# The first chunk of a macaron block: normalisation on VectorE, another order of loads and memsets

### Which function is being tuned?

```python
x = x + 0.5 * ffn(layernorm(x), w_gate, w_up, w_down)
x = x + attention(layernorm(x), Wq, Wk, Wv, memory, memory_norm, memory_weight)
x = x + 0.5 * ffn(layernorm(x), w_gate, w_up, w_down)

def ffn(x, w_gate, w_up, w_down):      # integer weights, 384 hidden columns, times 1/127
    h = silu(x @ w_gate.T) * (x @ w_up.T)
    return h @ w_down.T
# attention: softmax(q k / sqrt(8)) v * (1 - w) + memory read * w,   w = sigmoid(memory_weight)
# layernorm: (x - mean) / sqrt(var + 1e-5)
```

### What was edited?

For the first chunk alone VectorE normalises with mean and scale (`tensor_scalar`: subtract, multiply), and ScalarE's part is skipped. The weights get two semaphores: VectorE casts gate and up ahead of that normalisation and the down weights later, and the loads of the second chunk and of the down weights are issued by SyncE once gate and up have landed. GpSimd sets the identity first, calls the power once on constants, and sets `v_all` later, with the other two large memsets. The mixing weights' exponentials and their arithmetic stand ahead of the first stage's loop. The warm-up has 18 calls instead of 14.

```diff
@@ sync
             load_n(0, 0)
-            load_n(0, 1)
             sp.dma_start(mw[:, :], bass.AP(memory_weight.tensor, memory_weight.offset, [[0, P], [1, 1]])
                          ).then_inc(mw_loaded, 16)
+            sp.wait_ge(up_loaded, 16 * 2)
+            load_n(0, 1)
+            sp.dma_start(w_int[:, 2, :].rearrange("p (k d) -> p k d", k=KH),
+                         wd_t.rearrange("(k p) d -> p k d", p=P)).then_inc(down_loaded, 16)
             load_r(0, 0)
@@ gpsimd
             def constant_rows():
+                pool.memset(v_all[:, :, :], 1.0).then_inc(ones_set, 1)
                 pool.memset(q_op[:, :, :].bitcast(f32), 0.0).then_inc(op_set, 1)
...
-            pool.memset(neg_half[:, :], -0.5)
-            pool.memset(neg_one[:, :], -1.0)
-            pool.memset(neg_16[:, :, :], -1.0)
-            pool.memset(mem_s[:, :], 0.0).then_inc(zeroed, 1)
             pool.memset(ident[:, :], 0.0)
...
+            pool.memset(neg_half[:, :], -0.5)
+            pool.memset(rstd[:, 1, 0, :], 1.0)
+            pool.memset(neg_one[:, :], -1.0)
+            pool.memset(neg_16[:, :, :], -1.0).then_inc(pow_set, 1)
+            pool.wait_ge(pow_set, 1)
+            pool.tensor_tensor(rstd[:, 1, 1, :], rstd[:, 1, 0, :], neg_half[:, :], ALU.pow).then_inc(pow_set, 1)
+            pool.wait_ge(pow_set, 2)
+            pool.memset(mem_s[:, :], 0.0).then_inc(zeroed, 1)
...
-            pool.memset(v_all[:, :, :], 1.0).then_inc(ones_set, 1)
             chunk_loop(pool, phase1)
@@ scalar
             for n, w in enumerate((wg_t, wu_t)):
-                act.dma_start(w_int[:, n, :], w).then_inc(w_loaded, 16)
-            act.dma_start(w_int[:, 2, :].rearrange("p (k d) -> p k d", k=KH),
-                          wd_t.rearrange("(k p) d -> p k d", p=P)).then_inc(w_loaded, 16)
+                act.dma_start(w_int[:, n, :], w).then_inc(up_loaded, 16)
+            act.wait_ge(mw_loaded, 16)
+            act.activation(mix[:, 0:1], mw[:, :], ACT.Exp, scale=-1.0)
+            act.activation(mix[:, 1:2], mw[:, :], ACT.Exp).then_inc(mw_exp, 1)
...
             def ffn_normalise(f, pair, h, tiles=range(TPC)):
+                if f is f1 and isinstance(pair, int) and 2 * pair + h == 0:
+                    return
@@ vector
             ffn_moments(f1, 0, 0)
+            dve.wait_ge(up_loaded, 16 * 2)
+            dve.tensor_copy(w_f[:, 0:2, :], w_int[:, 0:2, :]).then_inc(w_cast, 1)
+            dve.wait_ge(f1.root, 2)
+            for m in range(TPC):
+                step = dve.tensor_scalar(x_hat[:, 0, m, :], x_n[:, 0, m, :], mv[:, 0, m, 0:1], rstd[:, 0, 1, m:m + 1],
+                                         ALU.subtract, ALU.mult)
+            step.then_inc(f1.xhat, 1)
             ffn_moments(f1, 0, 1)
-            dve.wait_ge(w_loaded, 16 * 3)
-            dve.tensor_copy(w_f[:, :, :], w_int[:, :, :]).then_inc(w_cast, 1)
+            dve.wait_ge(down_loaded, 16)
+            dve.tensor_copy(w_f[:, 2, :], w_int[:, 2, :]).then_inc(w_cast, 1)
+            mixing_weights()
@@ tensor
             def ffn_down(f, pair, h):
+                if f is f1 and isinstance(pair, int) and 2 * pair + h == 0:
+                    pe.wait_ge(w_cast, 2)
...
-            stay_warm(14, pv_b)
+            stay_warm(18, pv_b)
```

More of the change, by code:

```diff
@@ L142, in build @@
         xn_in, xr_in = [sem("xn_in0"), sem("xn_in1")], [sem("xr_in0"), sem("xr_in1")]
-        w_loaded = sem("w_loaded")
+        up_loaded, down_loaded = sem("up_loaded"), sem("down_loaded")
         mem_loaded, mw_loaded = sem("mem_loaded"), sem("mw_loaded")
         zeroed, ones_set, ident_set, op_set = sem("zeroed"), sem("ones_set"), sem("ident_set"), sem("op_set")
+        pow_set = sem("pow_set")
         w_cast, mw_exp, mix_step = sem("w_cast"), sem("mw_exp"), sem("mix_step")
@@ L582, in phase1 @@
             def phase1(pair, h):
[L583 to L586, removed]
                 do(lambda *c: ffn_tanh(f1, *c, 1), pair, h, 0)
@@ L784, in phase1 @@
             def phase1(pair, h):
-                if isinstance(pair, int) and 2 * pair + h == 0:
-                    mixing_weights()
                 do(proj_elu, pair, h, -2)
```

### What does the profiler show before the change?

One profiled execution on the slowest core, in us unless ns is written; L12 is line 12 of the kernel. 1 busy time (PEld: TensorE's weight loads), 2 busy tenths in 40 slices (PEclk: granted clock), 3 DMA queues, 4 the chain that ended last, 5 costly groups with the idle time before them and its releaser, 6 DMA issues.

```text
span 866.7 us, 18068 instructions
## 1 busy us (share of the span) xinstructions
PE 844.9 (97%) x7020; PEld 373.9 (43%) x7020; DVE 764.1 (88%) x967; ACT 646.4 (75%) x1251; POOL 246.4 (28%) x561
## 2 busy tenths in 40 slices
PE   7999978999999999999999999999999999999997
PEld 4666644333333333333333333333333333334655
DVE  2788789999999999999999999999999999932675
ACT  3566521788888888888888888888888888987442
POOL 6334221022222333222222222233322233323320
PEclk8999975899999999999999999999999999999999
DMA  3133221011100000000001011001000000000011
GB/s 107 41 107 121 97 106 39 6 29 33 37 31 30 27 28 27 28 27 28 27 27 36 31 34 31 28 27 28 27 28 28 26 28 28 2 2 2 25 37 36
DMA packets 32824, 32.26 MB, mean 37 GB/s; under 512 B 11432, under 2 KB 26600, under 8 KB 32744
## 3 DMA queue, kind: packets, MB, share of 16 engines
q1 hardware_dynamic: 32056, 30.58, 11.4%
q10 hardware_dynamic: 688, 0.59, 0.2%
HBM read 21.73 MB, written 8.39 MB: 35 GB/s over the span
## 4 chain that ended last, share of the span: by engine, by line
PE 95%; DVE 2%; ACT 1%; DMA 0%; POOL 0%; issue 0%; DVEq 0%; ACTq 0%
PE read_b L984 33%; PE bank L971 27%; PE read_b L971 12%; PE wide L875 5%; PE bank L886 5%; PE wide L876 5%; PE wide L936 4%; DVE m_neg L756 1%; PE read_b L900 1%; PE bank L864 1%; PE bank L906 1%; PE read_b L914 1%; PE bank L893 1%; PE read_b L902 0%; DMA x_n<-x 0%; ACT xn_hat L530 0%
## 5 line engine op out<-in xcount | busy, mean ns | idle before, releaser
L756 DVE TENSOR_REDUCE m_neg<-wide 128x1 f32<-128x1024 f32 x512 | 611.6, 1216 | 13.3 <-PE wide L936 12.1
L608 ACT ACTIVATE probs<-bank 128x512 f32<-128x512 f32 x704 | 398.9, 596 | 71.3 <-PE bank L971 33.2
L936 PE MATMUL wide<-k_op,q_op 60*128 60x512 f32 x1024 | 386.0, 462 | 5.4 <-DVE m_neg L756 5.4
L984 PE MATMUL read_b<-probs,v 128*32 128x256 f32 x4096 | 321.2, 391 | 0.1
L971 PE MATMUL bank<-q_op,k_op 64*128 64x512 f32 x704 | 293.0, 451 | 0.0
L608 ACT ACTIVATE probs<-read_b 128x512 f32<-128x512 f32 x320 | 190.4, 595 | 43.2 <-PE read_b L971 29.9
L971 PEld LDWEIGHTS bank<-q_op,k_op 64*128 64x128 f32 x704 | 120.6, 185 | 148.5 <-ACT probs L608 122.0
L936 PEld LDWEIGHTS wide<-k_op,q_op 60*128 60x128 f32 x1024 | 157.5, 190 | 24.7 <-DVE m_neg L756 21.9
L984 PEld LDWEIGHTS read_b<-probs,v 128*32 128x32 f32 x4096 | 84.2, 108 | 170.6 <-ACT probs L608 131.7
L971 PE MATMUL read_b<-q_op,k_op 64*128 64x512 f32 x320 | 143.2, 448 | 0.0
L462 POOL TENSOR_TENSOR r_sum<-o_s,neg 128x16 f32<-128x16 f32 x32 | 93.3, 2915 | 23.2 <-DVE o_s L782 23.2
(11 more groups left out here) (86 smaller groups left out, 423.6 us busy)
## 6 DMA issues: line engine op xcount, KB each, us to landing
q_op<-q_spill SPq DMA_DIRECT2D x64, 128.0 KB
k_op<-k_spill SPq DMA_DIRECT2D x128, 64.0 KB
q_spill<-q_p SPq DMA_DIRECT2D x8, 512.0 KB
q_op<-m_rows SPq DMA_DIRECT2D x248, 4.0 KB
x_n<-x SPq DMA_DIRECT2D x8, 256.0 KB, 3.0
x_r<-x SPq DMA_DIRECT2D x8, 256.0 KB, 3.5
k_spill<-k_p SPq DMA_DIRECT2D x8, 256.0 KB
out<-out_c SPq DMA_DIRECT2D x8, 256.0 KB, 2.3
```

The lines of the kernel that those rows point to most:

```text
L608: act.activation(probs[:, i % 2, g, 4 * half:4 * half + 4, :].rearrange("p t s -> p (t s)"), t_b[(4 * i + q) % 3][:, :], ACT.Exp, scale=SM ...
L756: dve.tensor_reduce(m_neg[:, par, g, st:st + 1], wide[g][:, :], AX.X, ALU.max, negate=True).then_inc(a_used, 1)
L936: i = mm(wide[g][:, 512 * half:512 * half + 512], q_op[rows, slot, P * st:P * st + P], k_op[rows, slot, 512 * half:512 * half + 512], star ...
L984: m = mm(pv_b[VPAD * b:VPAD * b + VPAD, CH // 2 * g:CH // 2 * g + CH // 2], v9[:, par, i, :], probs[:, i % 2, g, :, SQ * b:SQ * b + SQ], s ...
```

### What were the times without the change?

| what | value |
|---|---|
| median of 3 runs | 868.66 us (866.8 to 869.21) |
| profiled execution, own time | 868.52 us |
| its span | 866.7 us |
| TensorE matmul busy | 844.9 us (97%) |
| VectorE busy | 764.1 us (88%) |
| ScalarE busy | 646.4 us (75%) |
| GpSimd busy | 246.4 us (28%) |
| mean granted TensorE clock | 0.974 of full speed |
| VectorE, one product of 128x512 (L674) | 687 ns |
| ScalarE, one normalisation of 128x128 (L530) | 488 ns |
| GpSimd, power for the first and the second chunk (L407) | 1.54 and 1.04 us |

### Did it help?

New time over old: 0.9952, so close to no change.

The changed kernel took 863.83 us (863.75 to 865.0, 6 runs) against 868.47 us for the kernel before beside it. The ratio is 0.9952 with a 95% interval of 0.9942 to 0.9963, which is 3.2 to 5.0 us less. The profiled execution's span went from 866.7 to 862.0 us.

The account below looks back on a forecast made before the run. It took the first 20 us as what changes, TensorE running almost gapless afterwards, so gains reach the end; 1.4 + 0.65 + 2.45 - 0.7 = 3.8 us gave 864.8 us, range 862.4 to 867.4.

Parts of the forecast that it names:

- a sum of 3.8 us: Ahead of the first chunk's down product: 1.4 + 0.65 + 2.45 - 0.7 = 3.8 us gained.
- The clock: First transposes and three matmul pairs: if TensorE stays at 2.4 GHz, they gain 0.65 and 2.45 us.
- The four more warm-up calls: TensorE's warm-up: 18 calls starting 0.25 us earlier end between 8.3 and 9.3 us, leaving hardly a gap before the transposes.
- The power: First chunk's power on GpSimd: 1.55 us against the second chunk's 1.04; the early call should pay that 0.5.
- The normalisation: First chunk: four VectorE passes, at most 0.25 us each, replace ScalarE's 1.65; x_hat ready near 8.6 instead of 10.28 us.
- a product that drops out: GpSimd's product behind the first chunk's power is no longer needed, saving 0.20 us.
- The costs: Two waits, some 0.4 us for the third hidden block and about 0.3 for the third chunk's scale, take off 0.7 us.
- the third hidden block's wait for the first one's product on VectorE: In the first chunk, the third hidden block waits some 0.4 us for the first block's product.
- the third chunk's scale: On GpSimd, three large memsets, 9 us in one row, hold this scale up by about 0.3 us.

### Why was the prediction right?

It forecast 864.8 us by a sum of 3.8 us gained on the chain ahead of the first chunk's down product. The profiled executions show 3.69 us there, and the measured time is 863.83 us. The main cause of the outcome is that TensorE kept its clock at 2.4 GHz over the idle time ahead of the first transposes. From the normalised chunk to the down product that brings 2.24 of the 3.69 us: 2.9 us from faster matmuls, less 0.67 us that TensorE then loses waiting for VectorE. The other 1.45 us are the earlier normalised chunk, which is also what shortened the idle time.

- **The clock.** The forecast was that a short gap ahead of the transposes leaves the granted clock at 2.4 GHz, and that transposes and the first three matmul pairs fall from 1.12, 2.04, 1.71 and 1.53 us to about 0.45, 1.1, 0.86 and 0.86. It was right. The gap went from 2.41 to 0.75 us, the first two pairs take 1.10 and 0.87 us, and the first four together 3.68 us instead of 6.14. The transposes came to 0.66, not 0.45 us: they take 0.45 where TensorE runs into them without a gap. With a warm-up of 24 calls and nothing else changed, the kernel before has these durations too and took 866.19 us instead of 868.58. The changed kernel with a warm-up of only 6 calls, a gap of 3.63 us and the clock at 1.2 GHz, took 867.24 us and needed 12.92 us from the normalised chunk to the down product, as the kernel before did (12.91), where the changed kernel needs 10.67. The Trainium skill, "TensorE: Matmul & The Clock Gate", section "What's actually happening", says that the throttled level is the default and that activity releases it; the traces agree, with 0.50 behind the long gaps and 1.00 behind the short ones.
- **The four more warm-up calls.** The forecast counted on 18 calls that end between 8.3 and 9.3 us; they ended at 8.14. But they did not decide: with 14 calls the changed kernel took 864.42 us, its gap was 0.83 us and its clock held. In these runs the shorter gap came from the earlier normalised chunk. The warm-up's own duration varies: the same 36 matmuls took 6.06 us in one execution and 7.01 us in another.
- **The power.** The step that failed was that the early call on constants "should pay that 0.5". The power did fall from 1.54 to 1.04 us, but without the early call it takes 1.05, and the down product starts at 19.49 instead of 19.50 us. It was not long for being the first call, so this term of the sum came out right by luck, through some other part of the change. What remains is an explanation by overlap, argued from the rows and not tested alone: in the kernel before, VectorE cast the weights from 7.55 to 8.28 us, while the power ran from 6.78 to 8.32; in the changed kernel the cast runs from 5.79 to 6.32, and the GpSimd addition under it takes 0.44 us instead of 0.23. VectorE's moments of the second chunk overlapped the long power too. Their first step, from 6.35 to 7.22, hardly explains it, as the addition and the product that GpSimd ran beside it took their usual 0.23 and 0.20 us; their second, from 7.26 to 7.64, no run separates from the cast. The other 23 powers of that kernel take 1.04 us. The Trainium skill, "GPSIMD Engine Reference", section "1. Specifications", says that GpSimd shares its SBUF interfaces with VectorE and contends with those VectorE instructions that run in a two-port mode or read two inputs from SBUF; these rows fit that, but no run shows whether the cast is such an instruction.
- **The normalisation.** The normalised chunk was expected near 8.6 us and came at 8.83. The sum did not go by that 8.6, which would be 1.7 us earlier, but by 1.4: 0.5 from the power, 0.20 from a product that drops out, 0.65 from VectorE's passes. Measured were 1.45, with other parts. VectorE's four passes take 1.11 us, 0.28 each, where the estimate was at most 0.25 each; the addition under the cast takes 0.21 more. On the other side the sum left out that the chunk's load lands earlier, so that the moments start at 4.58 instead of 4.93 us. In the five profiled kernels with the new order of loads they start at 4.31 to 4.58, in the two with the old order at 4.80 and 4.93; that fewer loads run beside it is the likely reason, not tested alone. As one account: 0.35 from the load, 0.50 from the power, less 0.21 for the addition, and 0.81 from the power's end to the normalised chunk make 1.45. With ScalarE normalising in the changed kernel, that last stretch took 1.96 us instead of 1.15.
- **The costs.** The forecast took off 0.7 us: 0.4 for the third hidden block's wait for the first one's product on VectorE, 0.3 for the third chunk's scale, held up on GpSimd by three memsets in one row. TensorE did idle 0.41 us for the third block, but the first matmul pair behind that idle time took 1.12 instead of 0.86 us, so the wait cost 0.67. The memsets cost nothing: GpSimd's scale for the third chunk starts at 20.87, with its moments done near 20.6, but TensorE needs that chunk only at 25.61 us, and there it is still 3.69 us ahead of the kernel before (29.30). That the two costs add up to the 0.7 of the forecast is luck.
- **What came on top.** Behind the first stage the profiled execution wins about 1 us more. Between VectorE's scaling of the memory read for the second-last chunk and for the last one lie 12.38 us instead of 13.34, with the clock at the full level for the last memory product. The changed kernel with 14 warm-up calls has the same instructions there and took 13.66. This goes with the timing of the clock, and differs between executions: the times of the kernel before alone run from 866.36 to 869.49 us in one series, with a mean granted clock from 0.978 to 0.972.

### What carries over to other kernels?

A warm-up is worth what it does to the last idle time ahead of the first real matmul; measure that gap and the granted clock behind it, not the number of calls. An unusually long first instruction is not a first-call cost until a run without the early call has shown it: look first at what the other engine did in those same tenths of a microsecond. Where one engine runs without gaps for the rest of a stage, a microsecond gained at the start is still there at its end: 3.69 us at the first chunk's down product (19.5 us) and 3.71 us at a later one (79.16 instead of 82.87 us). The times of whole runs are coarser: with the longer warm-up alone the gain lies anywhere from 0.3 to 3.5 us by its interval, and it is the start times in the traces that give the two shares, 2.24 and 1.45 us.

### What did the runs show of the hardware that was not expected?

In the kernel before with 24 warm-up calls the windows of TensorE (stretch, length, busy with instructions, granted clock, DMA share, GB/s) show fewer matmuls in a microsecond early in the warm-up than late in it, at the same granted clock on the page:

```profile
6.00:7.00 1.00, 1.00 (x7) 1.00 1.20 290
...
9.00:10.00 1.00, 1.00 (x11) 1.00 0.00 0
```

The loads that run early are not the reason. In the changed kernel the slower microsecond is the one without any:

```profile
5.00:6.00 1.00, 1.00 (x8) 1.00 0.00 0
6.00:7.00 1.00, 1.00 (x12) 1.00 0.77 223
```

The start times of these matmuls lie 0.21 us apart at first and 0.11 us apart later, as between the half and the full level. The step comes at 7.8 us in the first of these kernels and at 5.8 in the second, where each trace holds its first change of the clock (7.77 and 5.83 us). So a granted clock of 1.00 at the very start of a trace, ahead of its first change, is not to be trusted; the durations are.
